# Cross attention with eight heads: query and key weights of a head multiplied beforehand

**Profile.** One profiled execution on the slowest core, in us unless ns is written; L12 is line 12 of the kernel. 1 busy time (PEld: TensorE's weight loads), 2 busy tenths in 40 slices (PEclk: granted clock), 3 DMA queues, 4 the chain that ended last, 5 costly groups with the idle time before them and its releaser, 6 DMA issues. The chain is left out here.

```text
span 1257.2 us, 19737 instructions
## 1 busy us (share of the span) xinstructions
PE 1006.9 (80%) x4878; PEld 695.3 (55%) x4878; DVE 962.1 (77%) x1799; ACT 775.6 (62%) x2017; POOL 315.9 (25%) x480
## 2 busy tenths in 40 slices
PE   4167777576897438888637999999999996699998
PEld 2011111255675325555436888888888885577775
DVE  8379999867787838888885777777777776688886
ACT  3279999644443439999434666666666664444444
POOL 6000000123211510000353343343343333212120
PEclk8655555575998659999858999999999998699999
DMA  2678440000000162230000000000000000000001
GB/s 73 96 107 288 50 42 0 0 1 1 1 0 0 31 107 31 27 31 0 1 1 0 1 1 1 0 0 0 0 0 0 0 1 1 0 1 0 0 0 33
DMA packets 27540, 29.14 MB, mean 23 GB/s; under 512 B 3643, under 2 KB 26735, under 8 KB 27119
## 3 DMA queue, kind: packets, MB, share of 16 engines
q1 hardware_dynamic: 27503, 28.70, 13.0%
HBM read 22.14 MB, written 6.55 MB: 23 GB/s over the span
## 5 line engine op out<-in xcount | busy, mean ns | idle before, releaser
L499 ACT ACTIVATE banks<-banks,ah_minus_max 128x512 f32<-128x512 f32 x256 | 171.2, 1373 | 27.6 <-DVE ah_minus_max L485 27.6
L485 DVE TENSOR_REDUCE ah_minus_max<-banks 128x1024 f32 x128 | 156.0, 1224 | 41.2 <-PE banks L470 30.7
L470 PE MATMUL banks<-a_k_stack,a_q_stack 96*128 x256 | 131.5, 620 | 68.6 <-ACT banks L499 38.1
L1577 POOL TENSOR_SCALAR e_probs<-e_probs,e_inverse 128x589 f32<-128x589 f32 x128 | 97.5, 762 | 227.2 <-DVE e_inverse L1818 227.2
L499 ACT ACTIVATION_READ_ACCUMULATOR banks<-banks,ah_minus_max x256 | 153.8, 920 | 0.0
L1740 ACT ACTIVATE e_probs<-banks,e_minus_max 128x589 f32<-128x589 f32 x128 | 95.8, 749 | 62.6 <-DVE e_minus_max L1822 62.6
L470 PEld LDWEIGHTS banks<-a_k_stack,a_q_stack 96*128 x256 | 26.9, 105 | 173.3 <-issue 170.4
L1321 ACT ACTIVATE dh_probs<-banks,dh_minus_max 128x256 f32<-128x256 f32 x256 | 117.9, 477 | 5.3 <-DVE dh_minus_max L1287 4.5
L1831 DVE TENSOR_TENSOR e_turned_low<-banks,e_turned_high 128x512 fp32r<-128x512 f32 x128 | 88.4, 691 | 32.1 <-ACT e_turned_high L1751 29.5
L1287 DVE TENSOR_REDUCE dh_minus_max<-banks 128x1024 f32 (+1 forms) x64 | 78.2, 1223 | 37.4 <-PE banks L1213 36.1
L1822 DVE TENSOR_REDUCE e_minus_max<-banks 128x1 f32<-128x589 f32 x128 | 97.7, 763 | 4.0 <-PE banks L1612 3.9
(11 more groups left out here) (347 smaller groups left out, 2697.4 us busy)
## 6 DMA issues: line engine op xcount, KB each, us to landing
k_w<-in_w SPq DMA_DIRECT2D x1, 3280.0 KB, 22.9
split_scratch<-a_split_parts SPq DMA_DIRECT2D x8, 384.0 KB, 9.6
a_q_stack<-split_scratch SPq DMA_DIRECT2D x24, 128.0 KB
a_k_stack<-split_scratch SPq DMA_DIRECT2D x24, 128.0 KB
d_q_stack<-split_scratch SPq DMA_DIRECT2D x24, 128.0 KB
k_w<-in_w SPq DMA_DIRECT2D x1, 2048.0 KB, 13.7
k_w<-in_w SPq DMA_DIRECT2D x1, 1992.0 KB, 9.2
split_scratch<-d_split_parts SPq DMA_DIRECT2D x4, 384.0 KB, 5.8
```

Of the source, the lines that this page charges most:

```text
L470: last = pe.matmul(k.ps[:, 2 * i + j, :], k.q_stack[0:KROWS, b % 2, bass.ds(head, 1), q * P:(q + 1) * P] .rearrange("p a t -> p (a t)"), k ...
L485: dve.tensor_reduce(minus_max[:, bass.ds(pair * 2 + i // 2, 1), 2 * (i % 2):2 * (i % 2) + 2] .rearrange("p a q -> p (a q)"), k.ps[:, 2 * i ...
L499: last = act.activation(k.ps[:, 2 * i + j, :], k.ps[:, 2 * i + j, :], ACT.Exp, bias=minus_max[:, bass.ds(head, 1), q:q + 1] .rearrange("p ...
L1577: pool.tensor_scalar(at, at, inverse[:, q:q + 1], 1.0, ALU.mult, ALU.mult).then_inc(sem["normed"], 1)
```

**Timings so far.**

- time, median of 3 (lowest, highest): 1250.18 us (1247.21, 1251.02)
- profiled execution: span: 1257.2 us
- busy over the span: PE, PEld: 1006.9 us (80%), 695.3 us (55%)
- DVE, ACT, POOL: 962.1 us (77%), 775.6 us (62%), 315.9 us (25%)
- first projection of the head loop, first score: 663.81 us, 671.35 us
- one unit (first score matmuls at 810.00 and 821.60): 11.60 us
- 512-wide float32 DVE operation with a bias, mean: 751 ns
- maximum of 589 scores on DVE; exponential on ACT, means: 763 ns; 749 ns

**Task.**

```python
xn = _layernorm(x, gamma_media, beta_media)
ln = _layernorm(latents, gamma_lat, beta_lat)
q = ln @ Wq + bq                                  # 128 -> 8 heads of 128
kv_input = jnp.concatenate([xn, ln], axis=1)      # 77 + 512 tokens
kv = kv_input @ Wkv + bkv
k, v = jnp.split(kv, 2, axis=-1)
q, k, v = (to_heads(q), to_heads(k), to_heads(v))
q = q * DH ** (-0.5)
sim = jnp.einsum('bhid,bhjd->bhij', q, k)
attn = jax.nn.softmax(sim, axis=-1)
out = jnp.einsum('bhij,bhjd->bhid', attn, v)
return out.transpose(0, 2, 1, 3).reshape(b, -1, INNER) @ Wo + bo
```

**Change tried.** With biases, the score of query token x and key token y is (Wq'x + bq)(Wk'y + bk). The change multiplies `e_qT` and `e_kT` of a head once beforehand (`score_w`, split in high and low), projects the query tokens with it and multiplies them with the tokens in `kvT_high` and `kvT_low` themselves. No keys are projected, neither for latents nor for media. The part with bk that is the same for a whole row of scores is computed beforehand for all rows and heads (`row_shift`) and enters the exponential's bias. Media scores are split matmuls of 78 columns now, three a tile, and GpSimd no longer sums the query's parts. The products of value and output weights move to the start of `attn1_out_latents`.

```diff
@@ attn1_out_latents, gpsimd @@
-            pool.tensor_scalar(weight(k, "e_q"), weight(k, "e_q"), scale, 1.0, ALU.mult, ...
+            pool.memset(ones[:, :], 1.0).then_inc(sem["pad_set"], 1)
+            pool.tensor_tensor(bias_pairs[:, :], k.cols[:, at_q:at_q + XH], k.cols[:, at_k:at_k + XH],
+                               ALU.mult).then_inc(sem["pad_set"], 1)
+            for g in range(2):
+                at = slice(4 * g * D, 4 * (g + 1) * D)
+                pool.wait_ge(sem["score_w_taken"], g + 1)
+                pool.tensor_copy(k.score_w[:, 0, at], score_w[:, at]).then_inc(sem["score_high"], 1)
+                pool.wait_ge(sem["score_high"], g + 1)
+                pool.tensor_tensor(k.score_w[:, 1, at], score_w[:, at], k.score_w[:, 0, at],
+                                   ALU.subtract).then_inc(sem["score_w"], 1)
@@ attn1_out_latents, vector @@
+            dve.wait_ge(sem["key_bias_done"], 1)
+            dve.tensor_scalar(k.row_shift[:, :, :], k.ps[:, 7, 0:T * XH].rearrange("p (t h) -> p t h", t=T), scale,
+                              None, ALU.mult).then_inc(k.kv_ready, 1)
@@ attn1_out_latents, tensor @@
+            pe.wait_ge(k.w_loaded["e"], 16)
+            for bank, (left, right) in ((4, ("e_qT", "e_kT")), (6, ("e_vT", "e_o"))):
+                for g in range(2):
+                    for j in range(4):
+                        h = slice((4 * g + j) * D, (4 * g + j + 1) * D)
+                        last = pe.matmul(k.ps[:, bank + g, j * D:(j + 1) * D], weight(k, left)[:, h],
+                                         weight(k, right)[:, h], start=True, stop=True)
+                    last.then_inc(sem["folded"], 1)
...
             pe.wait_ge(sem["media_low"], 3)
+            pe.wait_ge(sem["pad_set"], 2)
             for h in range(XH):
+                at = slice(h * D, (h + 1) * D)
+                pe.matmul(k.ps[:, 6, h:h + 1], weight(k, "e_kT")[:, at], col(k, "e_bq", h), start=True, stop=True)
+                pe.matmul(k.ps[:, 6, XH + h:XH + h + 1], weight(k, "e_qT")[:, at], col(k, "e_bk", h), start=True,
+                          stop=True)
...
+            for b in range(B):
+                pe.wait_ge(sem["low"], b + 1)
+                for q in range(QT):
+                    at = slice(q * P, (q + 1) * P)
+                    out = k.ps[:, 7, (b * QT + q) * XH:(b * QT + q + 1) * XH]
+                    pe.matmul(out, k.kvT_high[:, b, at], key_bias[:, 0, :], start=True, stop=False)
+                    pe.matmul(out, k.kvT_high[:, b, at], key_bias[:, 1, :], start=False, stop=False)
+                    pe.matmul(out, k.kvT_low[:, b, at], key_bias[:, 0, :], start=False, stop=False)
+                    last = pe.matmul(out, ones[:, :], bias_pairs[:, :], start=False, stop=True)
+            last.then_inc(sem["key_bias_done"], 1)
@@ xattn1_heads, tensor @@
-            def scores(s, h, b, q):
+            def scores(s, b, q):
                 v, t = b % 2, slice(q * P, (q + 1) * P)
-                three(pair(q)[:, 0:S], qT[:, v, 0, t], qT[:, v, 1, t], kT[:, v, 0, :], kT[:, v, 1, :])
-                pe.matmul(pair(q)[:, S:KV], q_full[:, v, t],
-                          media_kT[:, bass.ds(h % 2, 1), b, 0:C].rearrange("p a c -> p (a c)"), start=True,
-                          stop=True).then_inc(sem["scored"], 1)
+                for at in (slice(0, S), slice(S, KV + 1)):
+                    last = three(pair(q)[:, at], qT[:, v, 0, t], qT[:, v, 1, t], k.kvT_high[:, b, at],
+                                 k.kvT_low[:, b, at])
+                last.then_inc(sem["scored"], 1)
...
-                        if more:
-                            pe.wait_ge(sem["q_low"], u + 2)
-                            project_k(u + 1, nb)
...
-                        if b == B - 1 and not last:
-                            pe.wait_ge(sem["k_low"], u + 2)
-                            project_media()
@@ xattn1_heads, vector (in scalar, high_k and media_keys are gone too) @@
             def maximum(s, h, b, q):
                 dve.wait_ge(sem["scored"], s + 1)
                 dve.tensor_reduce(minus_max[:, q:q + 1], pair(q)[:, 0:KV], AX_X, ALU.max,
-                                  negate=True).then_inc(sem["max_ready"], 1)
+                                  negate=True).then_inc(sem["max_found"], 1)
+                dve.wait_ge(sem["max_found"], s + 1)
+                shift = k.row_shift[:, b * QT + q, bass.ds(h, 1)]
+                dve.tensor_scalar(shifted[:, q:q + 1], minus_max[:, q:q + 1], shift, shift, ALU.subtract,
+                                  ALU.add).then_inc(sem["max_ready"], 1)
...
-                if more:
-                    low_k(u + 1, nh, nb)
```

More of the change, by code:

```diff
@@ L49 @@
                   ("c_gu", 9 * 2 * D), ("c_down", 9 * D), ("d_q", D), ("d_k", D), ("d_v", D), ("d_out", D),
-                  ("e_q", XH * D), ("e_k", XH * D), ("e_vT", XH * D), ("e_o", XH * D), ("f_gate", 32),
+                  ("e_qT", XH * D), ("e_kT", XH * D), ("e_vT", XH * D), ("e_o", XH * D), ("f_gate", 32),
                   ("f_gu", 17 * 2 * D), ("f_down", 17 * D)]:
@@ L451, in _ @@
                          ).then_inc(k.media_loaded, 16)
-            load_weights(sp, k, "cd", COLS["c_gate"][0], COLS["e_q"][0])
-            load_weights(sp, k, "e", COLS["e_q"][0], COLS["f_gate"][0])
+            load_weights(sp, k, "cd", COLS["c_gate"][0], COLS["e_qT"][0])
+            load_weights(sp, k, "e", COLS["e_qT"][0], COLS["f_gate"][0])
             load_weights(sp, k, "f", COLS["f_gate"][0], W_COLS)
@@ L1342, in attn1_out_latents @@
         attnT = wide[:, :, :].rearrange("p (b q) d -> p b (q d)", b=B)
-        names = ["inv_ready", "wide_ready", "invT", "attn_ready", "projected", "x_ready", "biased", "scaled_w",
+        names = ["inv_ready", "wide_ready", "invT", "attn_ready", "projected", "x_ready", "biased", "score_w_taken",
                  "scaled", "shifted", "media_scaled", "media_shifted", "in_psum", "media_in_psum", "high", "low",
-                 "media_high", "media_low", "token_high", "media_token_high", "folded", "bias_sum", "pad_set", "w_high", "w_ready"]
+                 "media_high", "media_low", "token_high", "media_token_high", "folded", "bias_sum", "pad_set", "score_high",
+                 "score_w", "bias_taken", "key_bias_done"]
         sem = {x: m.sem(x) for x in names}
@@ L1348, in attn1_out_latents @@
         scale = float(D) ** -0.5
+        score_w = m.sb("score_w", [P, XH * D])
+        key_bias = m.sb("key_bias", [P, 2, XH], F32R)
+        ones = m.sb("ones", [P, P])
+        bias_pairs = m.sb("bias_pairs", [P, XH])
         @block.gpsimd
@@ L1359, in _ @@
                 norm_rstd(pool, k, nm, b)
[L1361 to L1366, removed]
+            pool.memset(ones[:, :], 1.0).then_inc(sem["pad_set"], 1)
+            at_q, at_k = COL["e_bq"][0], COL["e_bk"][0]
+            pool.tensor_tensor(bias_pairs[:, :], k.cols[:, at_q:at_q + XH], k.cols[:, at_k:at_k + XH],
[7 more added lines that the diff above has]
+                                   ALU.subtract).then_inc(sem["score_w"], 1)
             pool.memset(k.kvT_high[:, :, S + C:].bitcast(F32), 0.0).then_inc(sem["pad_set"], 1)
@@ L1370, in _ @@
                 norm_rstd(pool, k, n, b)
-            pool.wait_ge(sem["scaled_w"], 1)
-            split_query_key(pool, k, 0, sem["w_high"], 0, sem["w_ready"])
+            pool.wait_ge(sem["score_w"], 1)
+            copy_query_weights(pool, k, 0, k.kv_ready)
             for b in range(B):
@@ L1436, in _ @@
             dve.wait_ge(sem["bias_sum"], 1)
-            dve.tensor_scalar(k.out_bias[:, :], k.ps[:, 6, 0:1], col(k, "e_bo"), None,
+            dve.tensor_copy(key_bias[:, 0, :], k.ps[:, 6, XH:2 * XH]).then_inc(sem["bias_taken"], 1)
+            dve.tensor_scalar(k.query_bias[:, :], k.ps[:, 6, 0:XH], scale, None, ALU.mult)
+            dve.wait_ge(sem["bias_taken"], 1)
+            dve.tensor_tensor(key_bias[:, 1, :], k.ps[:, 6, XH:2 * XH], key_bias[:, 0, :].bitcast(F32),
+                              ALU.subtract).then_inc(sem["bias_taken"], 1)
+            dve.tensor_scalar(k.out_bias[:, :], k.ps[:, 6, 2 * XH:2 * XH + 1], col(k, "e_bo"), None,
                               ALU.add).then_inc(k.kv_ready, 1)
+            dve.wait_ge(sem["key_bias_done"], 1)
+            dve.tensor_scalar(k.row_shift[:, :, :], k.ps[:, 7, 0:T * XH].rearrange("p (t h) -> p t h", t=T), scale,
+                              None, ALU.mult).then_inc(k.kv_ready, 1)
         @block.tensor
         def _(pe):
+            pe.wait_ge(k.w_loaded["e"], 16)
[6 more added lines that the diff above has]
+                    last.then_inc(sem["folded"], 1)
             for b in range(B):
@@ L1444, in _ @@
                 transpose_batch(pe, k, wide, b, b).then_inc(sem["invT"], 1)
+            pe.wait_ge(sem["score_w_taken"], 4)
             for b in range(B):
@@ L1458, in _ @@
                 transpose_batch(pe, k, n2.out, b, b).then_inc(sem["in_psum"], 1)
[L1460 to L1466, removed]
```

(84 more changed lines are left out.)

9 lines of the change are left out of this document (removed).

**Outcome.** Slower: a run takes 2.0% more time than it did.

The changed kernel took 1279.80 us (median of 4 runs, 1273.08 to 1281.23) against 1250.60 us of the kernel before. The ratio is 1.0196, with a 95% interval of 1.0156 to 1.0236: 2% slower. The two medians lie 29 us apart; the ratio puts it at some 24 us and the two profiled spans (1257.2 and 1279.4 us) at 22 us.

The account below looks back on a forecast made before the run. The prediction took TensorE, without idle time at full clock, to bound the head loop. It summed 1250 us less 19 (loop units) plus 5 (net loss before the loop) to near 1237 us, range 1226 to 1260.

Parts of the forecast that it names:

- 19 us from the units: Head loop, 32 units: net saving of about 0.6 us a unit, 19 us in all.
- 16 one-column matmuls took 1.95 us at the low clock, 0.12 us each.: Before the head loop: price of a narrow matmul, 0.12 us, taken from the kernel before.
- perhaps 9 us if the clock rises: Before the first projection: the 112 added narrow matmuls cost 9 us instead of 13 us with a rising clock.
- The term forecast at 9 to 13 us: Before the first projection: 112 added narrow matmuls at 0.12 us, 13 us, perhaps 9 us.
- 3 to 7 us lost: Before the loop, net: added narrow matmuls, less 2.4 us of folding leaving the tail and some 4 us back.
- Net about 0.6 us of 11.6 us: Head loop, per unit: TensorE savings less dearer media scores and 0.2 us of VectorE stall.
- TensorE's own saving: Head loop, per unit: 0.71, 0.08, 0.1 and perhaps 0.16 us removed, 0.1 to 0.2 us added.
- The media scores: Head loop: three narrow split matmuls cost about 0.2 us against 0.18 us a pair, 0.1 to 0.2 us more per unit.
- The 0.16 us for a plain float32 pair no longer standing between two split groups: Head loop, TensorE: perhaps 0.16 us saved per unit where that pair no longer stands.
- The shift on VectorE: Head loop: four tiny operations a unit, each waiting for its own maximum, taken as 0.2 us of new stall.
- From the first projection to the first score ... some 4 us back.: Start of the head loop: only one projection remains there instead of 7.5 us, some 4 us back.
- The strongest way to the other side: Head loop: narrow split matmuls at four cycles a column, 1.1 us more per unit, 1256 us; slower overall given 0.33.

**Why the prediction was wrong.**

I forecast 1237 us, 13 us faster; the kernel became about 24 us slower. The main cause is 128 narrow matmul instructions between the finished tokens and the first projection of the head loop, 112 of them new there: 48 of one column for the biases and 80 of eight columns for the row shift, the part of a score that all keys share. They take 0.213 us each at a granted clock of 0.50. The stage ahead of the loop (`attn1_out_latents`, to the first projection) grew from 48.9 to 72.7 us. With the 80 of them that compute the row shift left out it shrank to 55.3 us, and the ratio to the kernel before from 1.0196 to 1.0043.

That is why it became slower. The forecast missed by more, some 38 us, since it also expected the head loop (32 units, each one head and one batch) to pay: 19 us from the units and 4 us from its start. The loop took 388.1 us before and after.

**"16 one-column matmuls took 1.95 us at the low clock, 0.12 us each."** This price of a narrow matmul failed first. The duration was right and the clock beside it was not: the kernel before ran them at a granted clock of 1.00, which had risen during the folding matmuls right ahead of them. I had looked only at windows of 20 us, with 0.50 and 0.74. The change itself moves the folding away, so the new matmuls met 0.50, and the same 16 instructions took 3.55 us. The second half of the step, "perhaps 9 us if the clock rises", failed as well: it did not rise among them. With twelve 512-column matmuls put ahead of them, the first 40 or so one-column ones did cost 0.11 us, but then, at about 659 us of that profile and with no gap between the narrow ones, the clock was back at half, and the stage was only 3.6 us shorter. The term forecast at 9 to 13 us was 24 us (112 times 0.213). With the faster loop start counted in, I had set 3 to 7 us lost; measured are 23.7 less 4.3, 19 us.

The Trainium skill, "TensorE: Matmul & The Clock Gate", section "What's actually happening", says that the clock is set by how busy TensorE has been recently. Here the records of the changed kernel show TensorE busy for 6.00 of 6.00 us, from 660 to 666 us, at a clock of 0.50; by a reading of that sentence that goes by busy records the clock would have risen, and the measurement decides. The same page of the Trainium skill, section "LDWEIGHTS (loading the stationary operand)", puts a weight load at its columns / 1.2 in ns, and each of these matmuls loads 128 columns first: an estimate of 107 ns. At full clock the traces agree, with 0.11 us from one one-column matmul to the next; at half clock they showed 0.213 us, and there the measurement decides.

**"Net about 0.6 us of 11.6 us" a unit.** Measured, a unit of heads 2 to 6 got longer, from 11.68 to 11.92 us. In heads 1 and 7 it got shorter (in head 1 from 11.7 to 11.4 us), so that the loop, with its faster start, stayed at 388.1 us. The sum itself was off a little: my terms add up to 0.65 to 0.75 us, 21 to 24 us in all, and not 0.6 and 19. Two terms were mis-sized:

- TensorE's own saving. With the small VectorE operation that applies the row shift left out of the loop, TensorE had no gap again and a unit took 11.35 us: 0.33 us saved, where my terms for TensorE add up to 0.85 to 0.95 us. The media scores cost 0.25 us a tile against 0.15 to 0.18 us, 0.28 to 0.4 us a unit, not 0.1 to 0.2. The 0.16 us for a plain float32 pair no longer standing between two split groups did not come back: the wide matmul takes 0.31 us to its successor behind three narrow split matmuls as it did behind the pair. I had put down to the change of type what goes with a short matmul ahead. And the two groups of four transposes that now stand together, where the key projection stood between them, take 0.84 us and not twice 0.36: 0.12 us lost.
- The shift on VectorE. I set 0.2 us of stall a unit; leaving the operation out gave 0.57 us in heads 2 to 6 (11.92 to 11.35) and 12.6 us in the loop. It stands between the maximum and the exponential of each of a unit's four tiles. The mean distance between their starts in these heads was 1.24 us with it and 0.94 us without, and VectorE waited 41.6 us for exponentials in 300 us of the changed kernel against 22.6 us in the kernel before. I had judged VectorE by its busy share, 29.89 of 40 us, which does not show such waits. Reading the shift at a fixed address, and not at one taken from the register that holds the head, made the distance 1.13 us and a unit 11.46 us, so most of the stall came with the register. (VectorE still waited 38.5 us for exponentials then: the total of these waits does not measure the loss.)

The Trainium skill, "VectorE: DVE Perf Modes", section "The TRN2 errata — SBUF-src ops pay a fixed extra latency per instruction", says that an operation with an SBUF source pays a fixed latency per instruction: "many small tiles pay it per-tile". The trace agrees: the shift touches one element a partition and lasts 273 ns.

**"From the first projection to the first score ... some 4 us back."** Right: 7.5 us became 3.3 us.

**The strongest way to the other side**, narrow split matmuls at four cycles a column, was not the way it went: three of 78 columns pass in 0.25 us at full clock, where 0.45 us was feared. Its 1256 us was also added up wrongly, as the 0.2 us of stall a unit was left out of it; with them it would have been near 1263 us. The forecast's own terms, and not this rival, held the loss. The folding as such is a small gain: with the row shift neither computed nor applied the kernel took 0.9957 of the time before (0.9929 to 0.9984).

**What to carry to other kernels.**

Price narrow matmuls with the granted clock of their own few microseconds, and ask whether the change takes away the work that had raised it; here a row of 128 narrow ones ran at half clock to its end. Before an algebraic saving moves work into a prologue, count instructions there and not columns: here 128 narrow ones, 16 of which had been there before, took 27 us, more than the 96 wide key matmuls taken from the loop (96 times 0.235 is 23 us). An operation between a maximum and its exponential belongs to a chain and can cost time even where its engine is a quarter idle. Its price is not simply its delay times the number of tiles: here the first 0.19 us of delay a tile cost 0.03 us each, and the last 0.11 us cost 0.11. So ask how much delay the chain can take before the other engine waits. A term that is subtracted and added again, as here, had best not be there.

**What the runs showed of the hardware.**

- One-column float32 matmul instructions start 0.213 us apart at a granted clock of 0.50 and 0.11 us apart at 1.00; those of 8 columns, float32 or split, start 0.213 us apart at 0.50 and were not seen at 1.00. 512-column split matmuls start 0.23 us apart at 1.00, but the first one behind a narrow matmul is followed only after 0.31 us.
- In the kernel with twelve 512-column matmuls ahead, the granted clock fell from 1.00 to half at about 659 us, while TensorE worked without a gap on one-column matmuls, the first of which had started at 654.35 us. In the changed kernel it stayed at 0.50 through all 128 narrow ones.
- A VectorE operation of one element a partition with two scalar operands lasted 273 ns. With its operand's address taken from a register, the queue had 57 ns entries and the operation started 0.91 instead of 0.80 us after the maximum; four of these a unit made 0.46 us of a unit (11.92 against 11.46 us).
